# Two of every 87 edge tiles of a graph layer fetched row by row by the queues of SP and ScalarE, beside GpSimd's indirect gathers

## The diff under test

The two calls of `sum_messages` become calls of a new function `sum_by_turns`. It groups the steps by turns of 87; 18 turns make 1,566 steps. In each turn, positions 70 and 86 (BY_ROW) are not gathered by POOL. Position 70 is fetched by ACT and position 86 by SP: one small DMA turns the column of 128 source nodes into a row (L683), eight register loads of 16 nodes each read it (L686), and 128 DMAs fetch one row of 1 KB each (L689), with a register operation before each (L688). Each of the two has one buffer (`by_row`), so the fetch for the next turn may begin when the step of this turn has been multiplied; PE waits for four semaphores at these steps.

POOL gathers the other 85 steps of a turn, 1,530 in a layer instead of 1,568, with a ring of 17 slots. It now waits before every fifth gather for `s_multiplied`, and once a turn for the indices, which ACT copies 87 columns at a time. POOL's loop body covers two turns: 170 gathers, with their waits 244 instructions. LEAD and SUM_BANKS become 3, and DVE reads its node numbers three at a time. DVE's loop body is a turn of 582 instructions, ACT's two turns of 550, SP's one turn of 272, by the built program.

```diff
--- before.py
+++ after.py
@@ -44,6 +44,19 @@
 MORE_ROUNDS = EDGE_ROWS // RING - ROUNDS
 assert EDGE_ROWS % RING == 0 and EDGE_ROWS >= STEPS and RING % SUM_BANKS == 0 and RING % LEAD == 0
 STEP_ROOM = EDGE_ROWS + LEAD
+
+TURN = 87
+BY_ROW = (70, 86)
+TURN_RING = 17
+TURN_BANKS = 3
+TURN_CHECK = 5
+TURNS = -(-EDGE_TILES // TURN)
+ROW_SEMS = 4
+ROW_BATCH = 16
+assert TURNS % 2 == 0 and TURN % TURN_BANKS == 0 and (TURN - len(BY_ROW)) % TURN_RING == 0
+MORE_FIRST = TURNS * TURN
+MORE_SUMS = -(-(STEPS - MORE_FIRST) // RING)
+assert MORE_FIRST + MORE_SUMS * RING <= EDGE_ROWS
 
 COLS = 512
 CHUNKS = NODES // COLS
@@ -635,6 +648,154 @@
                     dve.tensor_tensor(where, where, partial[:, k % SUM_BANKS, 0:C].rearrange("p (g n) -> p g n", g=CG),
                                       ALU.add).then_inc(s_added, 1)
                     build(k % LEAD, n + LEAD).then_inc(s_onehot, 1)
+
+
+def sum_by_turns(nc, d, t, source, name):
+
+
+    with phase(nc, name) as (sb, ps, sem, ctx):
+        gathered = [p for p in range(TURN) if p not in BY_ROW]
+        ring_of = {p: n % TURN_RING for n, p in enumerate(gathered)}
+        use_of = {p: n // TURN_RING for n, p in enumerate(gathered)}
+        USES = len(gathered) // TURN_RING
+        messages = sb("messages", [P, TURN_RING, C], F32)
+        by_row = sb("by_row", [P, len(BY_ROW), C], F32)
+        row_index = sb("row_index", [1, len(BY_ROW), P], I32)
+        indices = sb("indices", [P, 2, TURN], I32)
+        onehot = sb("onehot", [P, TURN_BANKS, P], F32)
+        partial = ps("partial", [P, TURN_BANKS, 512], F32)
+        s_message = [sem(f"s_message{k}") for k in range(TURN_RING)]
+        s_row = [[sem(f"s_row{b}_{n}") for n in range(ROW_SEMS)] for b in range(len(BY_ROW))]
+        s_column = [sem(f"s_column{b}") for b in range(len(BY_ROW))]
+        s_index = sem("s_index")
+        s_onehot = sem("s_onehot")
+
+        s_multiplied = sem("s_multiplied")
+        s_added = sem("s_added")
+        passed = sem("passed")
+        sums = t["sums"]
+        block = ctx.enter_context(nc.Block())
+
+        def fetch_rows(eng, regs, b, turn):
+
+            step = turn * TURN + BY_ROW[b]
+            with nc.allow_non_contiguous_dma(reason="one word of each partition"):
+                eng.dma_start(row_index[0:1, b, :], t["edge_src"][:, bass.ds(step, 1)]).then_inc(s_column[b], 16)
+            gate(eng, s_column[b], (turn + 1) * 16, passed)
+            for first in range(0, P, ROW_BATCH):
+                eng.load(regs, row_index[0:1, b, first:first + ROW_BATCH])
+                for n in range(ROW_BATCH):
+                    node = eng.snap(regs[n], min_val=0, max_val=NODES_PAD - 1)
+                    eng.dma_start(by_row[first + n:first + n + 1, b, :], source[bass.ds(node, 1), :]
+                                  ).then_inc(s_row[b][n % ROW_SEMS], 16)
+
+        def row_registers(eng):
+
+            return [eng.alloc_register(f"{name}_row{n}") for n in range(ROW_BATCH)]
+
+        @block.sync
+        def _(sp):
+            regs = row_registers(sp)
+            fetch_rows(sp, regs, 1, 0)
+            with sp.Fori(0, TURNS - 1) as i:
+
+                gate(sp, s_multiplied, i * TURN + (TURN + BY_ROW[1] + 1), passed)
+                fetch_rows(sp, regs, 1, i + 1)
+
+            sp.wait_ge(s_added, TURN_BANKS + TURNS * TURN)
+
+        @block.scalar
+        def _(act):
+            def copy_indices(turn, u):
+
+                act.activation(indices[:, u, :], t["edge_src"][:, bass.ds(turn * TURN, TURN)],
+                               ACT.Copy).then_inc(s_index, 1)
+
+            regs = row_registers(act)
+            copy_indices(0, 0)
+            copy_indices(1, 1)
+            fetch_rows(act, regs, 0, 0)
+
+            def turn_of(i, u):
+
+                gate(act, s_multiplied, i * TURN + (TURN + BY_ROW[0] + 1), passed)
+                fetch_rows(act, regs, 0, i + 1)
+                gate(act, s_multiplied, (i + 2) * TURN, passed)
+                copy_indices(i + 2, u)
+
+            with act.Fori(0, TURNS // 2 - 1) as r:
+                for u in range(2):
+                    turn_of(r * 2 + u, u)
+            act.wait_ge(s_multiplied, (TURNS - 1) * TURN + BY_ROW[0] + 1)
+            fetch_rows(act, regs, 0, TURNS - 1)
+
+        @block.gpsimd
+        def _(pool):
+
+            with pool.Fori(0, TURNS // 2) as r:
+                for u in range(2):
+                    i = r * 2 + u
+                    gate(pool, s_index, i + 1, passed)
+                    for n, p in enumerate(gathered):
+                        if n % TURN_CHECK == 0:
+
+                            last = n + TURN_CHECK - 1 - TURN_RING
+                            before = gathered[last] + TURN if last >= 0 else gathered[last]
+                            gate(pool, s_multiplied, i * TURN + (before + 1), passed)
+                        pool.indirect_dma_start(messages[:, ring_of[p], :], None, source,
+                                                bass.IndirectOffsetOnAxis(ap=indices[:, u, p:p + 1], axis=0)
+                                                ).then_inc(s_message[ring_of[p]], 16)
+
+        @block.tensor
+        def _(pe):
+            pe.sem_inc(s_multiplied, TURN)
+            with pe.Fori(0, TURNS) as i:
+                for p in range(TURN):
+                    n = i * TURN + p
+                    pe.wait_ge(s_onehot, n + 1)
+
+                    pe.wait_ge(s_added, n + 1)
+                    if p in BY_ROW:
+                        b = BY_ROW.index(p)
+                        for q in range(ROW_SEMS):
+                            pe.wait_ge(s_row[b][q], (i + 1) * (16 * P // ROW_SEMS))
+                        rows = by_row[:, b, :]
+                    else:
+                        pe.wait_ge(s_message[ring_of[p]], i * (16 * USES) + 16 * (use_of[p] + 1))
+                        rows = messages[:, ring_of[p], :]
+                    for g in range(CG):
+                        last = pe.matmul(partial[:, p % TURN_BANKS, g * P:(g + 1) * P],
+                                         rows[:, g * P:(g + 1) * P], onehot[:, p % TURN_BANKS, :],
+                                         start=True, stop=True)
+                    last.then_inc(s_multiplied, 1)
+
+        @block.vector
+        def _(dve):
+            def build(slot, step):
+
+                return dve.tensor_scalar(onehot[:, slot, :], t["iota"][:], t["edge_dst"][:, bass.ds(step, 1)],
+                                         t["edge_w"][:, bass.ds(step, 1)], ALU.is_equal, ALU.mult)
+
+            dve.sem_inc(s_added, TURN_BANKS)
+            for k in range(TURN_BANKS):
+                build(k, k).then_inc(s_onehot, 1)
+            regs = [dve.alloc_register(f"{name}_node{k}") for k in range(3)]
+            with dve.Fori(0, TURNS) as i:
+                for p in range(TURN):
+                    n = i * TURN + p
+                    if p % 3 == 0:
+
+                        dve.load(regs, t["step_nodes"][0:1, bass.ds(n, 3)])
+                        nodes = [dve.snap(r, min_val=0, max_val=NODES_PAD - 1) for r in regs]
+                    where = sums[:, :, bass.ds(nodes[p % 3], P)]
+
+                    dve.wait_ge(s_multiplied, TURN + n + 1)
+
+                    dve.wait_ge(s_added, TURN_BANKS + n)
+                    dve.tensor_tensor(where, where,
+                                      partial[:, p % TURN_BANKS, 0:C].rearrange("p (g n) -> p g n", g=CG),
+                                      ALU.add).then_inc(s_added, 1)
+                    build(p % TURN_BANKS, n + TURN_BANKS).then_inc(s_onehot, 1)
 
 
 def normalize_sums(nc, d, t, layer):
@@ -1745,14 +1906,14 @@
                 plan_steps(nc, d, t)
             t["sums"] = edges.enter_context(nc.sbuf_tensor("sums", [P, CG, NODES_PAD + P], F32))
             project_input(nc, d, t)
-            sum_messages(nc, d, t, d["h"], "c1", 0, ROUNDS)
+            sum_by_turns(nc, d, t, d["h"], "c1")
             with nc.If(wide > 0):
-                sum_messages(nc, d, t, d["h"], "c1_more", ROUNDS * RING, MORE_ROUNDS)
+                sum_messages(nc, d, t, d["h"], "c1_more", MORE_FIRST, MORE_SUMS)
             normalize_sums(nc, d, t, "c1")
             project_hidden(nc, d, t)
-            sum_messages(nc, d, t, d["h2"], "c2", 0, ROUNDS)
+            sum_by_turns(nc, d, t, d["h2"], "c2")
             with nc.If(wide > 0):
-                sum_messages(nc, d, t, d["h2"], "c2_more", ROUNDS * RING, MORE_ROUNDS)
+                sum_messages(nc, d, t, d["h2"], "c2_more", MORE_FIRST, MORE_SUMS)
             normalize_sums(nc, d, t, "c2")
             route_tokens(nc, d, t)
         for name, size in (("w1", EXPERTS * CG * HIDDEN), ("w2", EXPERTS * HG * C), ("b1", EXPERTS * HIDDEN),
```

## The program it belongs to

```python
def _hconv(x, src, dst, ew, w1, b1, w2, b2, g, b):
    h = jax.nn.relu(x @ w1 + b1)
    msg = ew[:, None] * h[src]
    agg = jax.ops.segment_sum(msg, dst, num_segments=x.shape[0])
    h = agg @ w2 + b2
    return jax.nn.relu(_bn(h, g, b))
...
h = _hconv(h0, src, dst, ew, ...)          # layer c1
h = jax.nn.relu(_bn(h, ...))
h = _hconv(h, src, dst, ew, ...)           # layer c2
```

## Baseline

| | us |
|---|---|
| three runs: median (lowest to highest) | 5939.43 (5933.58 to 5940.53) |
| span of the profiled execution | 5933.4 |
| stretch 194 to 2159 us (inside the sum of c1) | 1965.0 |
| stretch 2399 to 4364 us (inside the sum of c2) | 1965.0 |
| PE busy, whole span | 4953.2 (83%) |
| POOL busy, whole span | 3907.2 (66%) |
| DVE busy, whole span | 3325.4 (56%) |
| DMA engines, queue of POOL's software-made descriptors | 29.6% of the span |

### Its profile

The page is one execution under the profiler, slowest core; times in us unless marked ns, Lnnn a source line. Parts: engine busy times, 40 slices in busy tenths (PEclk is TensorE's granted clock), DMA queues, the critical chain, the costliest instruction groups (busy, mean ns, idle before and its releaser), DMA issues. The chain is left out here.

```text
span 5933.4 us, 96651 instructions
## 1 busy us (share of the span) xinstructions
PE 4953.2 (83%) x20263; PEld 3943.8 (66%) x20264; DVE 3325.4 (56%) x9391; ACT 1118.3 (19%) x2545; POOL 3907.2 (66%) x3930
## 2 busy tenths in 40 slices
PE   6799989899998886898899988989984755777776
PEld 5677767677776665676677766767763645666665
DVE  6555555555555556555555555555567755555554
ACT  3100000000000025000000000000037744444444
POOL 2577777777777734777777777777723764555555
PEclk9755555555555578655555555555575558999999
DMA  5333333333333321333333333333312533333333
GB/s 157 115 105 105 105 105 105 105 105 105 105 105 105 105 57 66 109 105 105 105 105 105 105 105 105 105 105 105 105 43 75 113 101 92 55 55 55 55 55 52
DMA packets 323442, 560.11 MB, mean 94 GB/s; under 512 B 101905, under 2 KB 213905, under 8 KB 323122
## 3 DMA queue, kind: packets, MB, share of 16 engines
q0 software_dynamic: 196304, 465.62, 29.6%
q1 hardware_dynamic: 114306, 81.01, 5.2%
q10 hardware_dynamic: 12768, 12.85, 0.7%
HBM read 479.80 MB, written 79.41 MB: 94 GB/s over the span
## 5 line engine op out<-in xcount | busy, mean ns | idle before, releaser
L607 PE MATMUL c_partial<-c_onehot,c_messages 128*128 128x128 f32 x12544 | 3552.2, 437 | 396.4 <-DMA c_messages<-h,c_indices 220.7
L592 POOL DMA_INDIRECT c_messages<-h,c_indices x3136 | 2964.1, 945 | 978.9 <-issue 953.7
L607 PEld LDWEIGHTS c_partial<-c_onehot,c_messages 128*128 128x128 f32 x12544 | 2767.1, 307 | 1181.7 <-DVE c_onehot L616 614.0
L635 DVE TENSOR_TENSOR sums<-sums,c_partial 128x256 f32 x3136 | 1322.2, 422 | 1784.1 <-PE c_partial L607 1776.1
L616 DVE TENSOR_SCALAR c_onehot<-iota,edge_dst,edge_w 128x128 f32<-128x128 f32 x3144 | 1089.1, 347 | 13.2 <-PEq L87 13.2
L582 ACT ACTIVATE c_indices<-edge_src 128x8 int32 x392 | 81.8, 209 | 3823.7 <-PE c_partial L607 3805.9
L1520 POOL DMA_INDIRECT out<-ffn_result,ffn_table x204 | 323.0, 1583 | 383.6 <-DMA out<-ffn_result,ffn_table 322.4
L1535 PE MATMUL ffn_ps_x<-ident,ffn_rows 128*128 128x128 f32 x416 | 90.9, 300 | 254.0 <-DMA ffn_rows<-tokens,ffn_table 251.1
L1501 POOL DMA_INDIRECT ffn_rows<-tokens,ffn_table x209 | 233.4, 1117 | 72.4 <-issue 64.0
L1676 DVE CAST ffn_xT_high<-ffn_xT 128x256 fp32r<-128x256 f32 x207 | 63.0, 304 | 372.3 <-ACT ffn_xT L1617 356.7
L1186 POOL DMA_INDIRECT table<-rt_entry,rt_slot x196 | 201.3, 1027 | 72.1 <-issue 51.9
(11 more groups left out here) (171 smaller groups left out, 4218.3 us busy)
## 6 DMA issues: line engine op xcount, KB each, us to landing
c_messages<-h,c_indices POOLq DMA_INDIRECT x3136, 2.7
pi_x<-in_x SPq DMA_DIRECT2D x14, 896.0 KB, 5.5
h<-pi_h ACTq DMA_DIRECT2D x14, 896.0 KB, 4.6
rt_x<-in_x SPq DMA_DIRECT2D x14, 896.0 KB
out<-rt_x SPq DMA_DIRECT2D x14, 896.0 KB, 13.1
tokens<-rt_tokens SPq DMA_DIRECT2D x14, 896.0 KB, 6.7
h<-ph_h SPq DMA_DIRECT2D x24, 512.0 KB, 2.9
ffn_w<-in_w SPq DMA_DIRECT2D x16, 512.0 KB, 10.4
```

The source lines that it names most:

```text
L592: pool.indirect_dma_start(messages[:, k, :], None, source, bass.IndirectOffsetOnAxis(ap=indices[:, k // HALF, k % HALF:k % HALF + 1], axis ...
L607: last = pe.matmul(partial[:, k % SUM_BANKS, g * P:(g + 1) * P], messages[:, k, g * P:(g + 1) * P], onehot[:, k % LEAD, :], start=True, st ...
L635: dve.tensor_tensor(where, where, partial[:, k % SUM_BANKS, 0:C].rearrange("p (g n) -> p g n", g=CG), ALU.add).then_inc(s_added, 1)
```

## On the chip

Run time went down by 1.7%.

The changed kernel takes 5841.68 us in the median of four runs (5836.50 to 5843.33); the kernel before takes 5939.05 beside it. The ratio is 0.9834, with a 95% interval of 0.9821 to 0.9848. The forecast was 5847, in a range of 5838 to 5910. The profiled execution has a span of 5841.6 us, where the working had 5841.1. That agreement is luck in part: the largest term was 9.7 us too large, and the routing of tokens, which was to stay as it was, became 9.3 us shorter.

What follows compares the result with a forecast made beforehand. POOL's number of gathers times 1.249 us was taken to bound the kernel. Span 5933.4 - 94.9 (gathers removed) + 2.6 (added on the path) = 5841.1, plus 6.0 from span to median gave 5847 us, range 5838 to 5910.

Steps and rivals of the forecast that it cites:

- the working: Whole kernel: the predicted span, 5933.4 - 94.9 + 2.6 = 5841.1 us, before 6.0 was added for the median.
- The bound: Both sums: POOL's number of gathers times 1.249 us sets the time, and everything else follows it.
- The removed gathers: Both sums: 38 fewer gathers a layer at 1.249 us save 47.5 us a layer, 94.9 us for two.
- The rival of slower gathers: POOL in the sums: gathers slow beside row fetches, 0.012 us each, 37 us in all, giving 5884; chance 0.09.
- What follows the gathers: Around the sums: last row-fetched step adds 1.2 us a layer, first index copy 0.1; together 2.6 us.
- The untouched phases: Phases behind the sums: they were to stay as they were, adding nothing.
- Around the span: Whole kernel: the median of the runs lies 6.0 us above the profiled span.
- The row fetches: SP and ACT: 0.56 us a row, 86 us in all against a turn of 106.2, so hidden with 20 to spare.
- a fetch longer than the turn: SP's or ACT's 128 DMAs outlast a turn, deciding from 0.72 us a row; at 1.3 a row, 8360 us; chance 0.12.
- DVE's halt: DVE's branch back in the sums: 4.6 us once a turn, within the 12 us before POOL feels it.
- POOL's loop: POOL's 244-instruction body was forecast not to halt; the rival, halts at 16 branches, cost 62 us, giving 5909; chance 0.09.
- Issue against transfer: Gathers: issue, not transfer, sets the pace; the no-change rival, transfers set it, gave 5942; chance 0.04 shared with another case.

Runs made afterwards that it cites:

- the kernel with SP alone: Against the changed kernel, SP fetches both row-fetched tiles of a turn and ScalarE (ACT) only copies indices: 6919.45 us.
- three tiles: Against the changed kernel, a third tile a turn is fetched by rows, half by SP, half by ACT: 5799.02 us (0.9768); split 56 to 72 rows, 5794.24 us (0.9761).
- some 730 instructions: Against the changed kernel, POOL's loop body covers six turns instead of two, about 732 instructions instead of 244: 5836.25 us (0.9832).
- the two shifts: Against the changed kernel, 96 or 32 never-run copies added to VectorE's code behind c2: 5845.54 us with 96, 5838.07 us with 32.
- the turns alone: Against the changed kernel, no row fetches: POOL gathers all 87 steps of a turn, ring of 29 slots: 5922.01 us (0.9977 to before).
- the unused row fetches: Against the changed kernel, POOL gathers all 87 steps; SP and ACT still fetch two tiles, which PE awaits but does not use: 5926.85 us (0.9986 to before).

## Afterwards

### Why the prediction was right, step by step

The path was right and so was the mechanism; that the sum came out so near is luck. The span fell by 91.8 us: 85.2 in the stretches of gathers, 0.4 around them and 9.3 in the routing, less the 3.1 by which everything else took longer (the FFN 4.0 in that execution). Forecast were 94.9 for the gathers, 2.6 more around them, and nothing else.

- *The bound.* Right. POOL's count of gathers times its pitch gives the sums, in all kernels with 1512 to 1568 gathers a layer whose row fetches fit into a turn.
- *The removed gathers.* Forecast 94.9 us, measured 85.2 in the two stretches of gathers. The term was too large by 9.8 = 3060 x 3.2 ns. The rival of slower gathers came true by a quarter: 3.2 ns where the earlier trace rows gave 12, and a third of it or less by the row fetches.
- *What follows the gathers.* Forecast 2.6 us more, measured 0.4 less: from the last gather to the last sum it takes 6.82 and 6.62 us instead of 7.22 and 7.14, and from the first index copy to the first gather 0.25 more a layer. The step that failed is the last one: it counted the row-fetched step behind the last gather, and not that the gathers at the end land late. Before, PE's last five steps, the padding, come up to 1.87 us apart and the last begins 5.4 us behind its gather's issue at 2152.20; their gathers land 3.7 to 5.3 us after their issue (the last five of c1, before), where 2.7 is usual:

```profile
DMA to landing us min/median/max: 3.7/4.5/5.3
```

After, only three padding steps are left, and the last needs no gather (PE's weight loads at the end of c1, after):

```profile
2113.56 0.93 PEld L767 LDWEIGHTS c_partial<-c_onehot,c_messages 128*128 128x128 f32 x4 [1.09 <-issue]
2115.02 0.93 PEld L767 LDWEIGHTS c_partial<-c_onehot,c_messages 128*128 128x128 f32 x4 [0.54 <-issue]
2115.83 0.97 PEld L767 LDWEIGHTS c_partial<-c_onehot,c_by_row 128*128 128x128 f32 x4
```

- *The untouched phases.* Forecast no change; the routing became 9.3 us shorter, by VectorE's loop, whose branches no longer halt it. The prediction looked at the new loops alone, not at old ones that the new code moves.
- *Around the span.* Forecast 6.0, by one profiled execution against the median; after, all four runs lie 1.7 to 1.8 above their spans, and no run on record lies more than 2.0 above its own. By that, some 4 of the 6.0 were that the profiled execution of before was quicker than the median one. With 1.7 the forecast would have been 5843.
- *The row fetches.* Right that they are hidden. A row cost 0.42 us on SP and 0.38 on ACT, not 0.56: an issue of one row takes 0.225 us, not 0.333, and the register operation and the move beside it 0.044 and 0.029, not 0.152. A load of 16 registers cost 1.23, not 0.64: four registers at 0.343 do not give the slope. With 3 us for the halt at SP's branch the turn's work was 70 us, not 86. That a fetch longer than the turn sets the pace was shown by the kernel with SP alone, and closer to the border by c1 and c2 with three tiles.
- *DVE's halt.* Right: 3.9 us a turn against 4.6, and POOL does not feel it.
- *POOL's loop.* Right: its 244 instructions do not halt the sequencer. The price of that rival, 62 us, was wrong: where the sequencer does halt, with some 730 instructions, the gathers issued ahead of it hide the 2.7 us. Nor does the length of a body decide alone, as I let it (244 nearer to 202 than to 298): VectorE's body of 298 halts or not by where it lies. Of "Runtime: NRT & Kernel Launch" of the Trainium skill, section "Instruction fetch mechanics", the runs bear out that a branch back to code that is no longer held halts the engine (4 us on VectorE, 2.7 on POOL's sequencer). They do not tell how much is held: pieces of 128, of which three stay and four do not, fit the two shifts, and so does that section's window of two blocks of 256, which a body of 298 can outgrow by lying across three; the packets here are of 8 KB.
- *Issue against transfer.* "DMA: Bandwidth & Descriptors" of the Trainium skill, section "Issuing engines are not separate DMA queues", holds that initiating DMAs on several engines saves only the time of initiating, usually small. As the prediction reads that, the time would have stayed near 5942; the runs gave 5842. Where the issue itself is the limit, 1.25 us a gather with the DMA engines 36 to 38% busy, another queue adds to it.

### What to carry to other kernels

If one queue's issue of DMAs sets the time, count its instructions and give the idle queues whole pieces of its work, as many as their own issue fits into the time between two uses of a buffer; here two, then three tiles of 87. Leave a few microseconds of that time free for the branch of a long loop, or the fetch falls behind turn by turn. And when code is added, look at the loops behind it too: one of them may begin or cease to halt at its branches, as the routing's did.

### What the runs showed of the hardware that was not expected

- POOL's sequencer took a branch 13.9 us ahead of the gather that stood before it in the program, so that its own halt of 2.7 us, in a loop of some 730 instructions, did not reach the gathers; on DVE, which waits for PE at each step, a halt of 3.9 us showed.
- A loop of VectorE halted 4 to 5 us at each branch back when shifted by 96 instructions, and not when shifted by 32; the phase took 10 us longer for it.
- A DMA of one row of 1 KB with an address from a register took 0.22 us to issue; a load of 16 registers took 1.23 us on SP and 1.30 on ACT.
- In the sums the granted clock of PE rose from 0.55 to 0.66, between its two levels of 1.2 and 2.4 GHz, while PE did the same work; the pitch of the gathers did not fall with it. It was 0.59 with the turns alone and 0.63 with the unused row fetches beside them. What raised it is not shown.
